# Softmax weights split before they are transposed, the affine step spread over a copy and one VectorE step, and new instruction lists

**Profile.** How to read it: one execution, slowest core, us unless ns; L and a number is a source line. 1 busy time by engine, 2 the same in 40 slices (tenths; PEclk the granted TensorE clock), 3 DMA queues, 4 the chain that set the end, 5 groups by cost and what they waited for, 6 DMA issues and landing times.

```text
span 453.6 us, 5638 instructions
## 1 busy us (share of the span) xinstructions
PE 382.5 (84%) x1670; PEld 211.2 (47%) x1670; DVE 336.3 (74%) x696; ACT 326.9 (72%) x587; POOL 169.0 (37%) x160
## 2 busy tenths in 40 slices
PE   1666636778777899989999998999989999999992
PEld 1352313334333465455555554545555564656541
DVE  4586967998999998888969539868999676743100
ACT  3468598977974277996785886997864495678583
POOL 2323446344332735232667304335222570173001
PEclk9956695698996999998999999999999999999996
DMA  7400000000000000010000000100000000001001
GB/s 213 154 1 24 23 25 23 1 1 1 23 1 1 0 0 2 1 29 19 1 1 11 14 0 1 25 0 2 0 11 14 1 1 0 1 1 25 23 1 46
DMA packets 10350, 8.19 MB, mean 18 GB/s; under 512 B 832, under 2 KB 9808, under 8 KB 10192
## 3 DMA queue, kind: packets, MB, share of 16 engines
q1 hardware_dynamic: 10320, 7.83, 6.0%
HBM read 5.73 MB, written 2.10 MB: 17 GB/s over the span
## 4 chain that ended last, share of the span: by engine, by line
PE 58%; DVE 17%; ACT 10%; issue 8%; POOL 2%; DMA 2%; SPq 0%; POOLq 0%; DVEq 0%; ACTq 0%
PE p L1363 12%; PE p L1348 10%; PE p L1315 6%; PE p L1275 3%; PE p L1294 3%; PE p L1188 3%; PE p L1350 3%; PE p L1269 2%; PE p L1286 2%; ACT ztok L508 2%; DMA xtok<-x 2%; PE p L1207 2%; DVE prod L1063 2%; DVE p L986 2%; PE p L1241 2%
## 5 line engine op out<-in xcount | busy, mean ns | idle before, releaser
L415 POOL TENSOR_TENSOR prod<-prod 128x512 f32<-128x512 f32 (+1 forms) x48 | 70.7, 1482 | 66.4 <-DVE prod L1063 65.0
L458 ACT ACT_TABLE_LOAD x53 | 68.0, 1283 | 1.7 <-PEq L1558 0.7
L1348 PE MATMUL p<-h,w 128*128 128x512 f32 x192 | 64.7, 462 | 0.2 <-ACT kv L652 0.2
L1363 PE MATMUL p<-he,wt 128*128 128x512 f32 x128 | 61.8, 600 | 0.0
L694 ACT ACTIVATE he<-p,be_c 128x512 f32<-128x512 f32 x64 | 42.3, 687 | 25.4 <-PE p L1350 13.4
L1063 DVE TENSOR_TENSOR prod<-p,kv 128x512 f32<-128x512 f32 x64 | 40.6, 684 | 7.4 <-PE p L1315 7.3
L1348 PEld LDWEIGHTS p<-h,w 128*128 128x128 f32 x192 | 35.0, 190 | 14.4 <-issue 7.6
L1315 PE MATMUL p<-attn,spread 128*128 128x512 f32 x128 | 39.2, 439 | 0.3 <-DVE prod L1063 0.3
L1020 DVE TENSOR_TENSOR prod<-p,kv 128x1024 f32<-128x1024 f32 x32 | 37.3, 1216 | 1.4 <-ACT kv L652 1.4
L1269 PE MATMUL p<-xg,wcm 128*128 128x512 f32 x96 | 31.7, 466 | 6.9 <-DVE df L935 2.3
L1275 PE MATMUL p<-kk,wt 128*128 128x512 f32 x64 | 32.4, 610 | 1.1 <-DVE kk L992 0.9
(11 more groups left out here) (213 smaller groups left out, 828.5 us busy)
## 6 DMA issues: line engine op xcount, KB each, us to landing
xtok<-x SPq DMA_DIRECT2D x16, 128.0 KB, 2.9
out<-otok SPq DMA_DIRECT2D x16, 128.0 KB, 2.4
prod<-setup_only SPq DMA_DIRECT2D x1, 1536.0 KB, 8.2
wt<-weights SPq DMA_DIRECT2D x1, 576.0 KB, 8.3
wt<-weights SPq DMA_DIRECT2D x1, 256.0 KB, 3.5
pen<-penalty_rows SPq DMA_DIRECT2D x1, 256.0 KB, 10.2
cst<-consts SPq DMA_DIRECT2D x1, 197.5 KB, 2.9
wt<-weights SPq DMA_DIRECT2D x1, 196.0 KB, 5.7
```

Of the source, the lines that this page charges most:

```text
L415: g.tensor_tensor(a, a, b, ALU.add).then_inc(s_add, 1)
L458: a.preload_act_table_set(functions)
L1348: t.matmul(ps("pre", 8 * j + e)[:, :], w1[:, wp, e * C:e * C + C], h2[j % 2][:, hp, :], start=(wp + hp == 0), stop=False)
L1363: t.matmul(ps("moe", j)[:, :], wt[:, W_2 + e * C:W_2 + e * C + C], he[:, (8 * j + e) % 3, :], start=False, stop=(e == E - 1)).then_inc(s_m ...
```

**Starting point.**

- median of 3 runs: 454.88 us
- the profiled execution: 455.38 us
- its span: 453.6 us
- PE (TensorE) busy: 382.5 us, 84%
- PEld (weight loads) busy: 211.2 us, 47%
- DVE (VectorE) busy: 336.3 us, 74%
- ACT (ScalarE) busy: 326.9 us, 72%
- POOL (GpSimd) busy: 169.0 us, 37%
- chain that ended last: PE 58%, DVE 17%, ACT 10%, issue 8%

**Reference program.**

```python
        scores = jnp.einsum('tbhd,sbhd->bhts', q, k) * scale
        attn = jax.nn.softmax(scores, axis=-1)
        ctx = jnp.einsum('bhts,sbhd->tbhd', attn, v).reshape(T, B, C)
...
        moe_out = out.reshape(T, B, C)
        return _layernorm(h + moe_out, ln2_g, ln2_b)
    x = L0_attn_x
    x = x + _L0_attn_ref(_layernorm(x, axis=-1), L0_attn_time_decay, L0_attn_time_first, L0_attn_W_tm, L0_attn_g1, L0_attn_b1, L0_attn_tmk, L0_attn_tmv, L0_attn_tmr, L0_attn_W_cm, L0_attn_W_cp, L0_attn_g2, L0_attn_b2, L0_attn_cmk, L0_attn_cmr)
    x = x + _L0_ffn_ref(_layernorm(x, axis=-1), L0_ffn_in_proj_w, L0_ffn_in_proj_b, L0_ffn_out_w, L0_ffn_out_b, L0_ffn_ln1_g, L0_ffn_ln1_b, L0_ffn_router_w, L0_ffn_router_b, L0_ffn_w1, L0_ffn_b1, L0_ffn_w2, L0_ffn_b2, L0_ffn_ln2_g, L0_ffn_ln2_b)
    return x
```

**Patch.** The order of split and transpose is turned round. The softmax weights stay in PSUM, ScalarE writes their rounded high part and VectorE the remainder side by side into `pr`, four key positions to a half, so that 4 positions x 16 heads x 2 parts fill 128 columns. TensorE transposes each half by itself (two sets of 4 transposes for each chunk instead of one), ScalarE copies each out of PSUM, and the expansion is one matmul for each key position, whose 0/1 matrix adds both parts. The scale g4 of the last layer norm moves into the copy out of PSUM, and b4 and the residual are added by one step of VectorE; ScalarE's affine step and GpSimd's addition are gone. All lists and the bank table are written anew: below, of the lists, only the stretch of TensorE's around the last chunk's expansion.

```diff
-        pr = sb("pr", [128, TILES, B, H])
+        pr = sb("pr", [128, TILES, 2, 2, B // 2 * H], F32R)
...
-        spread = sb("spread", [128, B * C], F32R)
+        spread = sb("spread", [128, B // 2 * C], F32R)
...
-            "aT": "02644277",
-            "ex": "4021402120125075240204605342536474747417255047253713714367427416",
...
+            "aT": "0153612110601565",
...
-            def ex_out(j):
-
-                pool.wait_ge(s_fa, j + 1)
-                g.tensor_tensor(fo[:, :, :], fo[:, :, :], xres[:, :, cols(0, j)], ALU.add).then_inc(s_fo, 1)
-
...
-                a.copy(spread[:, :], boot[:, U_SPREAD:U_SPREAD + B * C]).then_inc(s_spread, 1)
+                a.copy(spread[:, :], boot[:, U_SPREAD:U_SPREAD + B // 2 * C]).then_inc(s_spread, 1)
...
-                    a.copy(fo[:, :, :], v3(ln_src(j, st)[:, :])).then_inc(s_kept[st], 1)
+                    a.activation(fo[:, :, :], v3(ln_src(j, st)[:, :]), ACT.Identity, scale=V("g4")).then_inc(s_kept[st], 1)
...
-            def at_attn(j):
-
-                act.wait_ge(s_aT, j + 1)
-                after(act, s_exp, 8 * j)
-                after(act, s_attn, j)
-                a.copy(attn[:, 0, :], ps("aT", j)[:, :]).then_inc(s_ahi, 1)
+            def at_phi(j):
+                act.wait_ge(s_a, j + 1)
+                after(act, s_aT, 2 * j)
+                S = ps("sT", j)[:, :].rearrange("p (j u q) -> p j u q", j=TILES, u=2)
+                a.copy(pr[:, :, :, 0, :], S).then_inc(s_phi, 1)
+
+            def at_attn(j, u):
+
+                act.wait_ge(s_aT, 2 * j + u + 1)
+                after(act, s_exp, 8 * j - 4 + 4 * u)
+                a.copy(attn[:, u, :], ps("aT", 2 * j + u)[:, :]).then_inc(s_ahi, 1)
 
...
-            def ex_affine(j):
-                act.wait_ge(s_nrm["e"], j + 1)
-                a.activation(fo[:, :, :], fo[:, :, :], ACT.Identity, scale=V("g4"), bias=V("b4")).then_inc(s_fa, 1)
...
                 dve.wait_ge(s_sinv, j + 1)
-                after(dve, s_aT, j)
                 S = ps("sT", j)[:, :].rearrange("p (j s h) -> p j s h", j=TILES, s=B)
-                v.tensor_tensor(pr[:, :, :, :], S,
-                                sinv[:, :, :].unsqueeze(2).broadcast_to([128, TILES, B, H]),
-                                ALU.mult).then_inc(s_a, 1)
-
-            def at_alo(j):
-
-                dve.wait_ge(s_ahi, j + 1)
-                v.tensor_tensor(attn[:, 1, :], ps("aT", j)[:, :], attn[:, 0, :], ALU.subtract).then_inc(s_attn, 1)
+                v.tensor_tensor(S, S, sinv[:, :, :].unsqueeze(2).broadcast_to([128, TILES, B, H]), ALU.mult).then_inc(s_a, 1)
+
+            def at_plo(j):
+
+                dve.wait_ge(s_phi, j + 1)
+                S = ps("sT", j)[:, :].rearrange("p (j u q) -> p j u q", j=TILES, u=2)
+                v.tensor_tensor(pr[:, :, :, 1, :], S, pr[:, :, :, 0, :], ALU.subtract).then_inc(s_plo, 1)
...
+            def ex_out(j):
+                dve.wait_ge(s_nrm["e"], j + 1)
+                v.scalar_tensor_tensor(fo[:, :, :], fo[:, :, :], V("b4"), xres[:, :, cols(0, j)], ALU.add, ALU.add).then_inc(s_fo, 1)
...
-            def at_aT(j):
-                pe.wait_ge(s_a, j + 1)
-                transposes(ps("aT", j), pr[:, :, :, :].rearrange("p j s h -> p j (s h)"), s_aT)
+            def at_aT(j, u):
+                pe.wait_ge(s_plo, j + 1)
+                transposes(ps("aT", 2 * j + u), pr[:, :, u, :, :].rearrange("p j k q -> p j (k q)").bitcast(F32), s_aT)
 
             def at_expand(j, s):
 
                 if s == 0:
                     if j == 0:
                         pe.wait_ge(s_spread, 1)
-                    pe.wait_ge(s_attn, j + 1)
-                for part in range(2):
-                    ins = t.matmul(ps("ex", 8 * j + s)[:, :], spread[:, s * 128:s * 128 + 128], attn[:, part, :],
-                                   start=(part == 0), stop=(part == 1))
-                ins.then_inc(s_exp, 1)
+                    pe.wait_ge(s_ahi, 2 * j + 1)
+                elif s == 4:
+                    pe.wait_ge(s_ahi, 2 * j + 2)
+                t.matmul(ps("ex", 8 * j + s)[:, :], spread[:, s % 4 * 128:s % 4 * 128 + 128], attn[:, s // 4, :],
+                         start=True, stop=True).then_inc(s_exp, 1)
...
-            pe.wait_ge(s_he, 42); ex_in(5, 4); ex_out(4, 7); ln_spread(6, "h"); pe.wait_ge(s_y4, 7); ex_out(5, 0)
-            ex_in(5, 5); pe.wait_ge(s_a, 8); ex_in(5, 6); pe.wait_ge(s_he, 43); at_aT(7); pe.wait_ge(s_nrm["h"], 7)
-            at_router(6); pe.wait_ge(s_sq["e"], 5); pe.wait_ge(s_kept["e"], 5); ex_in(5, 7); pe.wait_ge(s_he, 44)
-            at_expand(7, 0); at_expand(7, 1); pe.wait_ge(s_lgsteps, 25); at_expand(7, 2); ex_out(5, 1); ex_out(5, 2)
-            pe.wait_ge(s_pv, 57); at_mask(6); ex_out(5, 3); pe.wait_ge(s_he, 45); at_expand(7, 3)
-            pe.wait_ge(s_pv, 58); at_expand(7, 4); pe.wait_ge(s_pv, 59); at_expand(7, 5); ex_out(5, 4)
-            pe.wait_ge(s_he, 46); at_expand(7, 6); pe.wait_ge(s_maskt, 7); at_expand(7, 7); ex_out(5, 5)
...
+            pe.wait_ge(s_nrm["h"], 7); at_router(6); ex_out(4, 7); pe.wait_ge(s_he, 41); ex_out(5, 0)
+            pe.wait_ge(s_he, 42); at_aT(7, 0); pe.wait_ge(s_lgsteps, 25); at_aT(7, 1); ex_out(5, 1); at_mask(6)
+            pe.wait_ge(s_he, 43); at_expand(7, 0); pe.wait_ge(s_he, 44); at_expand(7, 1); at_expand(7, 2)
+            pe.wait_ge(s_ahi, 16); at_expand(7, 3); pe.wait_ge(s_he, 45); at_expand(7, 4); pe.wait_ge(s_pv, 57)
+            at_expand(7, 5); pe.wait_ge(s_maskt, 7); at_expand(7, 6); pe.wait_ge(s_pv, 58); at_expand(7, 7)
+            ex_out(5, 2); ex_out(5, 3); ex_out(5, 4); pe.wait_ge(s_sq["e"], 5); pe.wait_ge(s_kept["e"], 5)
...
-    expand = np.zeros((B, H, B, C), f)
+    expand = np.zeros((2, B // 2, H, B, C), f)
     for s in range(B):
-        expand[s, :, s, :] = heads.T
+        expand[:, s % (B // 2), :, s, :] = heads.T
```

More of the change, by code:

```diff
@@ L232, in build @@
         s_pre, s_he, s_moe = sem("s_pre"), sem("s_he"), sem("s_moe")
-        s_fa, s_fo, s_oT, s_otok = sem("s_fa"), sem("s_fo"), sem("s_oT"), sem("s_otok")
+        s_fo, s_oT, s_otok = sem("s_fo"), sem("s_oT"), sem("s_otok")
         s_out = sem("s_out")
         HOME = {
[L237 to L253, removed]
-            "aT": "02644277",
-            "ex": "4021402120125075240204605342536474747417255047253713714367427416",
[L256 to L263, removed]
+            "xT": "06735335",
+            "xlT": "10011766",
+            "zT": "21133102",
+            "k": "32724737",
+            "v": "55441452",
+            "r": "46065674",
+            "cc": "50731774",
+            "cv": "15242673",
+            "hid": "35132463203105511416106102411436",
+            "mlp": "72244072",
+            "ac": "47203012",
+            "av": "00005643",
+            "q": "63601077",
+            "kq": "30125661",
+            "vq": "00156506",
+            "sc": "11200274",
+            "sT": "10105357",
+            "aT": "0153612110601565",
+            "ex": "1313131315365161366035073507315056210552264027602142164532654372",
+            "out": "51622223",
+            "hv": "52336156",
+            "lg": "15506257",
+            "mk": "12116573",
+            "pre": "1405125752262173310066212130021127367243163246547230202165370653",
+            "moe": "05350142",
+            "ev": "62640514",
+            "oT": "56156770",
             "bo": "7",
@@ L428, in _ @@
[L428 to L432, removed]
@@ new lines, in _ @@
+            at_add(3, 3); at_add(3, 4); at_add(3, 5); at_hlo(2); at_hlo(3); tm_kcarry(7); tm_bm(7); tm_am(7)
+            at_add(4, 0); at_add(4, 1); at_add(4, 2); tm_bb(7); tm_dcarry(7); tm_dl(7); at_add(4, 3); at_add(4, 4)
+            at_add(4, 5); tm_bv(7); tm_aacarry(7); tm_df(7); cm_xs(6); cm_xs(7); at_hlo(4); at_add(5, 0)
+            at_add(5, 1); at_add(5, 2); at_add(5, 3); at_add(5, 4); at_add(5, 5); at_hlo(5); at_add(6, 0)
+            at_add(6, 1); at_add(6, 2); at_add(6, 3); at_add(6, 4); at_add(6, 5); at_hlo(6); at_add(7, 0)
@@ L446, in _ @@
+            at_add(7, 1); at_add(7, 2); at_add(7, 3); at_add(7, 4); at_add(7, 5); at_hlo(7)
         @block.scalar
@@ new lines, in _ @@
+            tm_lnd(5); cm_relu(2, 2); ln_square(0, "h"); ln_square(3, "c"); at_exp(1); ln_rstd(0, "h")
+            ln_rstd(3, "c"); cm_relu(2, 3); cm_prev(3, 0); at_phi(1); ln_keep(3, "c"); at_hhi(0); cm_xhi(3)
+            cm_prev(3, 1); at_attn(1, 0); at_attn(1, 1); tm_zT(6); at_mask(0); cm_relu(3, 0); cm_relu(3, 1)
+            cm_tanh(3); ex_gelu(0, 0); ex_gelu(0, 1); ex_gelu(0, 2); tm_th(5); tm_alpha(5); tm_alpha1(5)
+            ln_square(2, "a"); ln_keep(2, "a"); ex_gelu(0, 3); ex_gelu(0, 4); ex_gelu(0, 5); tm_r1(7); ex_gelu(0, 6)
@@ new lines, in _ @@
+            ln_square(4, "c"); ln_keep(4, "c"); ex_gelu(0, 7); tm_lnq(7); ln_keep(0, "e"); ln_square(0, "e")
+            ln_rstd(4, "c"); ln_rstd(0, "e"); ln_rstd(2, "a"); tm_r12(7); cm_relu(3, 2); cm_relu(3, 3)
```

(90 more changed lines are left out.)

407 lines of the change are left out of this document (156 added, 251 removed).

**Estimate beforehand.** The prediction took TensorE's work, and after the last expert the steps in a row, to bound the kernel: 454.9 - 12.5 (TensorE) - 1.4 (tail) + 1 (waits) = 442 us, range 432 to 452 us.

**Effect.** The kernel now needs 1.7% more time.

The kernel after the change takes 462.7 us (median of 4 runs, 462.18 to 463.2) beside 454.61 us before (median of 4). The ratio is 1.017, with a 95% interval of 1.014 to 1.020: slower by about 8 us. The forecast was 442 us.

A forecast was written before the change was run, and what follows sets the result against it.

The forecast's parts named there:

- what counts is TensorE's work: From 180 to 420 us TensorE is busy 233.4 of 240 us, so its work sets the time, then the steps after the last expert.
- VectorE's order sets the pace before 180 us: First 2 of 8 chunks, where TensorE has holes: half of that quarter of the 14.3 us saving counted, leaving about 12.5 us.
- the halved expansion: Expansion on TensorE: 64 matmuls of 439 ns instead of 128 take away about half of 39.2 us, 19.6 us.
- the doubled transposes: Transposes of the softmax weights on TensorE: twice as many put back some 5.3 us, leaving 14.3 us less work net.
- the last norm: Kernel's end: scaling, affine step and GpSimd's addition become scaling and one VectorE step of about 0.7 us; tail some 1.4 us shorter.
- "1 us" for the further steps of ScalarE and VectorE: All chunks: about 3 us more on ScalarE and 5.6 us on VectorE; both have room, so 1 us shows as waits.
- The rival that was named, a longer way from softmax to the first product: Per chunk about 1.8 us longer; unhidden, 8 chunks add 14.6 us, giving 468 us; chance of slower 0.06.

**Why the prediction was wrong.**

The prediction took TensorE's work for the time, counted 14.3 us less of it, and came to 442 us. The kernel became 8 us slower instead, 462.7 us.

**What made it slower.** The main cause that the runs could isolate is ScalarE's new list, in which exp and ln alternate more often with tanh and gelu. Each change costs a table load of 1.283 us, and there are 65 of them and not 53. With 12 of them left out, by turning six tanh passes into copies, the changed kernel took 456.9 us, 1.0047 of before (1.0017 to 1.0077) and not 1.017: 5.6 of the 8 us, with an uncertainty of about 2 us. These 12 are not the very ones that the new list added: 8 of them fall in the first 140 us, where the new list has 6 more than the old. In the old kernel 12 loads added in the recurrence of chunks 3 to 5, and nothing else, cost 13.6 us (469.8 us, ratio 1.0298). The chain of work that ended last holds some 24 us of loads in the trace after the change and some 5 us in that of before. The way, as the traces suggest it: ScalarE is late with a copy of attention's projections out of PSUM, TensorE stands 5.08 us from 128.7 us on, its granted clock then is at the lower of its levels, 1.2 GHz, for 20.5 us (132.9 to 153.4 us in the trace after the change), and for the 80 us from 120 to 200 us it loses 13.4 us to the clock instead of 2.6 us. That the clock fell because of the hole is read from the order of the two in the trace; no run changed the one alone. With the 12 loads left out the hole was 3.43 us and the clock from 120 to 180 us 0.87 and not 0.74.

**The step that failed first: "what counts is TensorE's work".** It was read from the stage from 180 to 420 us, where TensorE has 6.6 us without a matmul. But the end of the kernel is set earlier too. Before 200 us TensorE waits, and what ScalarE and VectorE lose in the recurrence there shifts all that follows: with the 12 loads added in the old kernel, the recurrence's fifth chunk was 13.5 us late, and the end about as much. Nor is the rest of the kernel TensorE's alone: spare copies of ScalarE that all stand behind 141 us cost 4.3 us. The prediction granted that VectorE's order sets the pace before 180 us, and then priced nothing but TensorE's share of the change in that stretch.

**A mis-sized term: the halved expansion, put at 19.6 us of work and 12.5 us of net gain.** The second figure also counts the doubled transposes. One matmul for each key position in the old kernel, all else kept, gave 3.4 us (451.9 us, ratio 0.9925). The busy time of 39.2 us for 128 matmuls was halved. But matmuls in a row overlap and start about 0.23 us apart, so 64 of them take about 14.7 us, by an estimate from that distance. Moreover the 64 that are left stand more often singly between VectorE's products (685 ns each), and were busy for 27.4 us, 11.8 us less than before. TensorE's work in the whole change fell by 7.7 us. And 3.4 of the 11.8 us, not all, come back, although TensorE is busy 97% of the time from 180 to 420 us before the change: it waited more often instead.

**A term that held: the last norm.** Put at 1.4 us by the tail, it gave 2.0 us when made alone (453.5 us, ratio 0.9956, 0.9932 to 0.9981). After the whole change, the way from the scaling to the transposes at the end was 1.4 us shorter, 1.53 instead of 2.92 us, and a wait for the output buffer behind it took some of that back.

**A term that was far too small: "1 us" for the further steps of ScalarE and VectorE.** Two spare copies of ScalarE for each chunk, the number that the split adds, cost 4.3 us in the old order when nothing waited for them, and 5.6 us ahead of the step that waits. ScalarE was busy 72% of the span, and from 180 to 420 us 71 to 81%; the prediction read room in this, and the spare copies, all behind 141 us, show that of the 8 us that they add to its busy time more than half was not free. How much of it the changed kernel pays is not shown: with the second half's copies cut to 8 columns, and three of every eight transposes left out, it gained no more than the uncertainty.

**The rival that was named, a longer way from softmax to the first product (468 us), was not the cause either.** The way did grow, from 43.7 us to 62.1 us summed over 8 chunks, from the softmax's end to the start of the first product. But with ScalarE's rounding made free of its wait the changed kernel took 462.8 us, and with the second half's transposes and copies cut to a stub 462.2 us: no change beyond the uncertainty (intervals of the ratios 1.010 to 1.020 and 1.011 to 1.020).

**New lists were taken as neutral, and they are not.** The diff rewrites the order of every engine. The prediction put the new order at nothing without a reason, and could have counted the table loads, as the functions of ScalarE's list stand in plain order in the full diff: 65 against 53, 8 of the 12 ahead of the third chunk's gate.

**What stays open.** The halving (3.4 us) and the norm (2.0 us) should give 5.4 us, the loads cost 5.6 us, and the kernel is 7.7 us slower by the ratio: some 7.5 us are left. If ScalarE's two further copies cost in the new lists what the spare ones did in the old (4.3 to 5.6 us), 2 to 3 us remain, but these prices are from different orders and need not add up. The further transposes were not measured alone. The second half's work and the rounding's wait, in the new lists, are ruled out as causes of more than 3 or 4 us each. What remains beside them is the order itself, such as chunk 1's eight products, which VectorE does within 32.3 us after the change and within 9.7 us before, or the banks. Whether the operations would gain in an order without the further loads was not shown; set into the old lists by hand, with banks given out anew, they took 469.8 us.

**What to carry to other kernels.**

When a change rewrites an in-order list, count the table switches of ScalarE in it and look in which stage they fall: here 12 loads cost 13.6 us, nearly their whole time, where the other engines wait for a recurrence, and 5.6 us spread over another order, more than the 3.4 us that the halved matmuls gave. Work taken from the busiest engine is worth what one run with only that work removed shows; here 64 of 1670 matmuls, whose group was busy 11.8 us less without them, gave 3.4 us. Engines that are 70% busy on average can be the limit of one stage: read the rows of the first third of the span as carefully as those of the full one.

**What the runs showed of the hardware.**

A table load took 1283 ns in the mean of 65, and 12 more in the recurrence lengthened the kernel by 13.6 us, 1.1 us each. The Trainium skill, page "ScalarE: Activation LUTs", section "What ACT_TABLE_LOAD costs", gives 1283 ns for the load and 1380 ns for a drain, 2.66 us together. By that, 12 switches would be some 32 us, as an estimate from the page. The trace agrees with the first part alone: in the changed kernel the load at 125.51 us begins 0.03 us after the pass before it, and the next pass begins 0.01 us after its end, so the measurement decides for 1.28 us.

The expansion matmuls of 128x512 in float32r are 439 ns long in the mean of 128 that mostly follow each other, 0.23 us from start to start and all at the higher clock. With half as many in the old order the mean is 500 ns. After the change it is 498 ns for the 53 begun at the higher clock and 747 ns for the 11 at the lower, and half as many were busy for 73% of the time (28.5 of 39.2 us).
